# First attention of an early-fusion embedder: the scores' move out of PSUM, the mask and the maximum are done in another way, with new orders on the engines

**Trace summary.** How to read it: one execution, slowest core, us unless ns; L and a number is a source line. 1 busy time by engine, 2 the same in 40 slices (tenths; PEclk the granted TensorE clock), 3 DMA queues, 4 the chain that set the end, 5 groups by cost and what they waited for, 6 DMA issues and landing times. The chain is left out here.

```text
span 1450.1 us, 40446 instructions
## 1 busy us (share of the span) xinstructions
PE 1349.7 (93%) x14425; PEld 1159.6 (80%) x14434; DVE 1075.8 (74%) x2356; ACT 980.6 (68%) x3470; POOL 471.7 (33%) x534
## 2 busy tenths in 40 slices
PE   7799999999489999999998999999999999987887
PEld 6588888887389999999997788888888888875754
DVE  2588888887477777777774577777777777774988
ACT  2499999998347544444445587777777777782965
POOL 4255565444212121212120123222222322223955
PEclk9899999999799999999999999999999999997999
DMA  9101111000200000000000000000000000000002
GB/s 242 50 28 37 38 38 38 29 29 1 79 9 16 7 14 8 14 7 14 7 7 1 2 2 1 0 0 0 0 0 0 0 0 0 0 2 1 0 20 84
DMA packets 17997, 29.93 MB, mean 21 GB/s; under 512 B 3832, under 2 KB 8664, under 8 KB 17816
## 3 DMA queue, kind: packets, MB, share of 16 engines
q1 hardware_dynamic: 15544, 26.13, 6.1%
q0 software_dynamic: 1536, 2.53, 0.6%
q10 hardware_dynamic: 864, 0.59, 0.2%
HBM read 24.27 MB, written 3.74 MB: 19 GB/s over the span
## 5 line engine op out<-in xcount | busy, mean ns | idle before, releaser
L1219 ACT ACTIVATE f_silu<-f_psD 128x228 f32<-128x228 f32 x256 | 92.1, 360 | 176.7 <-PE f_psD L277 175.1
L720 ACT ACTIVATE a_E<-a_E,a_rmax 114x114 f32<-114x114 f32 x512 | 191.9, 382 | 22.9 <-DVE a_rmax L836 22.9
L1349 DVE TENSOR_TENSOR f_hid<-f_silu,f_psW 128x228 f32<-128x228 f32 x256 | 99.6, 389 | 85.4 <-ACT f_silu L1219 68.4
L793 POOL TENSOR_TENSOR a_E<-a_E,a_rinv 114x912 f32<-114x912 f32 x64 | 111.2, 1738 | 143.5 <-DVE a_rinv L857 143.5
L877 DVE TENSOR_TENSOR a_qkT_low<-a_psM,a_qkT_high 128x456 f16<-128x456 f32 (+1 forms) x192 | 119.4, 623 | 38.3 <-ACT a_qkT_high L683 26.6
L793 POOL TENSOR_TENSOR f_x<-f_x,a_rinv 114x912 f32<-114x912 f32 x64 | 108.7, 1709 | 118.4 <-DVE a_rinv L857 118.4
L275 PE MATMUL a_psM<-a_xT_high,a_late_high 128*128 128x228 f16 x512 | 136.1, 266 | 9.3 <-DVE a_qkT_low L877 7.3
L683 ACT ACTIVATE a_qkT_high<-a_psM 128x456 f16<-128x456 f32 (+1 forms) x160 | 87.1, 545 | 84.9 <-PE a_psM L277 78.6
L718 ACT ACTIVATE f_x<-f_x 114x114 f32<-114x114 f32 x512 | 144.0, 288 | 0.0
L275 PE MATMUL f_psU<-f_late_high,f_hid_high 128*114 128x256 bf16 x512 | 142.2, 278 | 1.0 <-DVE H L1369 0.2
L277 PE MATMUL f_psU<-f_late_high,f_hid_low 128*114 128x256 bf16 x512 | 139.8, 273 | 0.0
(11 more groups left out here) (257 smaller groups left out, 4308.3 us busy)
## 6 DMA issues: line engine op xcount, KB each, us to landing
a_next_piece<-f_late_dram SPq DMA_DIRECT2D x16, 256.0 KB, 2.7
a_after_piece<-a_late_dram SPq DMA_DIRECT2D x16, 256.0 KB, 2.9
f_next_piece<-a_late_dram SPq DMA_DIRECT2D x16, 256.0 KB, 2.7
out_dram<-H SPq DMA_DIRECT2D x32, 114.0 KB
f_x<-patches_dram SPq DMA_DIRECT2D x9, 384.0 KB, 11.9
raw_a_qk<-a_qk_dram SPq DMA_DIRECT2D x1, 1024.0 KB, 15.5
tok_W<-tok_W_dram SPq DMA_DIRECT2D x2, 384.0 KB, 4.1
f_x<-f_gate_dram SPq DMA_DIRECT2D x1, 768.0 KB, 4.6
```

The costliest lines, as they stand in the source:

```text
L720: m = act.activation(x, x, ACT.Exp, bias=rmax[d][0:S, n:n + 1], accum_out=total)
L793: pool.tensor_tensor(E[d][0:S], E[d][0:S], rinv[d][0:S, :].unsqueeze(2).to_broadcast([S, 8, S]), ALU.mult).then_inc(scaled, 1)
L1219: act.activation(act_s[j % 2][:].rearrange("p s k -> p (s k)"), psD[j % 2][:, 0:PAIR], ACT.Silu).then_inc(silu_done, 1)
L1349: dve.tensor_tensor(hid[j % 2][:].rearrange("p s k -> p (s k)"), act_s[k][:].rearrange("p s k -> p (s k)"), psW[k][:, 0:PAIR], ALU.mult).t ...
```

**Old kernel.**

- time, median of 2 runs: 1454.25 us (1454.18 to 1454.32)
- profiled execution: 1452.09 us, span 1450.1 us
- mean granted TensorE clock: 0.974
- busy over the span: PE 93%, PEld 80%, VectorE 74%, ScalarE 68%, GpSimd 33%
- first attention, exponentials' line 718: x512, first start 60.3 us, last start 364.1 us

**Task.**

```python
def _L0_attn_ref(hidden_states, w_attn, b_attn, w_proj, b_proj):
    ...
    qkv = hidden_states @ w_attn.T + b_attn
    q, k, v = jnp.split(qkv, 3, axis=-1)
    q, k, v = (split(q), split(k), split(v))            # 16 heads of 16
    w = jnp.einsum('bhnd,bhmd->bhnm', q, k) * jax.lax.rsqrt(float(D))
    w = jnp.where(mask > 0, w, NEG)                      # causal
    w = jax.nn.softmax(w, axis=-1)
    attn = jnp.einsum('bhnm,bhmd->bhnd', w, v)
    attn = attn.transpose(0, 2, 1, 3).reshape(B, S, E)
    return attn @ w_proj.T + b_proj

def reference(...):
    h = ...                                              # 36 patches and a class token, 77 words
    h = h + _L0_attn_ref(_layernorm(h, axis=-1), ...)
    h = h + _L0_ffn_ref(_layernorm(h, axis=-1), ...)
    h = h + _L1_attn_ref(_layernorm(h, axis=-1), ...)
    h = h + _L1_ffn_ref(_layernorm(h, axis=-1), ...)
    return h
```

**Modification.** In the first attention VectorE moves each duo's scores out of PSUM times the factor plus the mask (`mask_scores`), which frees `psS`; then it takes the negated maximum from SBUF (`largest`), and ScalarE's exponential takes that as bias from a tile, with no factor. The two mask matmuls per duo and the subtraction are gone. `rmax` has four buffers instead of two. The orders of the first attention's steps on TensorE, ScalarE, GpSimd and VectorE, and of the shared banks, are new; TensorE's loop begins after three unrolled slots instead of one. GpSimd's slot is split into one for each attention, and in the second that order is as it was.

```diff
--- before.py
+++ after.py
@@ -368,7 +368,7 @@
 
 
 
-    ident, identb, mask = c["ident"], c["identb"], c["mask"]
+    ident, mask = c["ident"], c["mask"]
     twin = HD == 16
     ROW = 32 if twin else 64
     HPT = P // ROW
@@ -377,8 +377,8 @@
     VN = HEADS * HD
     KO = HEADS // GROUPS
     BLOCKS = 8 // GROUPS
-    SCALE = float(HD) ** -0.5
     NBANK = 4
+    SCALE = HD ** -0.5 if twin else w["exp_scale"][0:S, 0:1]
 
     norm = Norm(name, c, H, sb, sem)
     xn = sb(name + "xn", [P, 2, D], F32)
@@ -391,7 +391,7 @@
         E = [sb(name + f"E{k}", [P, 8, S], F32) for k in range(DUOS)]
     else:
         E = [room[:, k * 8 * S:(k + 1) * 8 * S].rearrange("p (h k) -> p h k", h=8) for k in range(DUOS)]
-    rmax = [sb(name + f"rmax{k}", [P, 8], F32) for k in range(2 if twin else DUOS)]
+    rmax = [sb(name + f"rmax{k}", [P, 8], F32) for k in range(DUOS)]
     rsum = [sb(name + f"rsum{k}", [P, 8], F32) for k in range(DUOS)]
     rinv = [sb(name + f"rinv{k}", [P, 8], F32) for k in range(DUOS)]
     pT = [sb(name + f"pT{k}", [P, 8, S], F32) for k in range(2)]
@@ -405,8 +405,7 @@
         second, second_done = sb(name + "second", [P, 1], F32), sem(name + "second_done")
 
     xn_done = sem(name + "xn_done")
-    scores_done, max_done, sub_done, exp_done = (sem(name + n) for n in ("scores_done", "max_done", "sub_done", "exp_done"))
-    masked_done = None if twin else sem(name + "masked_done")
+    scores_done, masked_done, max_done, exp_done = (sem(name + n) for n in ("scores_done", "masked_done", "max_done", "exp_done"))
     inv_done, scaled, turned, pT_done = (sem(name + n) for n in ("inv_done", "scaled", "turned", "pT_done"))
     filled = [sem(name + f"filled{k}") for k in range(NBANK)]
     copied = [sem(name + f"copied{k}") for k in range(NBANK)]
@@ -420,8 +419,8 @@
 
 
     if twin:
-        ORDER = [("oT", 0), ("v", 0), ("oT", 1), ("xT", 0), ("proj", 0), ("oT", 2), ("qk", 0), ("qk", 1), ("qk", 2), ("oT", 3),
-                 ("qk", 3), ("proj", 1)]
+        ORDER = [("oT", 0), ("v", 0), ("oT", 1), ("xT", 0), ("oT", 2), ("qk", 0), ("proj", 0), ("oT", 3),
+                 ("qk", 1), ("qk", 2), ("qk", 3), ("proj", 1)]
         BACK = [("oT", 0), ("oT", 1), ("oT", 2), ("oT", 3), ("proj", 0), ("proj", 1)]
     else:
         ORDER = [("v", 0), ("v", 1), ("v", 2), ("oT", 1), ("v", 3), ("proj", 0), ("xT", 0), ("xT", 1), ("oT", 2),
@@ -506,12 +505,9 @@
                     return
                 s = d // 2
                 if d == 0:
-                    wait_copied(pe, (before(p), ("qk", QK_USES - 1) if p.first or not twin else ("proj", 1)))
+                    wait_copied(pe, (before(p), ("qk", QK_USES - 1)))
                 if not (p.first and d == 0):
-                    pe.wait_ge(sub_done if twin else masked_done, p.val(DUOS, d))
-                for e in range(2 if twin else 0):
-                    pe.matmul(psS[0:S, 4 * e:4 * e + 4, 0:S], identb[0:S, 0:S], mask[0:S], start=True, stop=False,
-                              skip_group_check=True)
+                    pe.wait_ge(masked_done, p.val(DUOS, d))
                 high, low = qkT[p.p0 % 2]
                 passes = ((low, high), (low, low)) if twin else ((high, high), (high, low), (low, high))
                 for i in range(4):
@@ -519,8 +515,7 @@
                         for e in range(2):
                             tile, row = head_place(i, 2 * (d % 2) + e)
                             m = pe.matmul(psS[0:S, 4 * e + i, 0:S], a[row:row + ROW, tile, s], b[row:row + ROW, QT + tile, s],
-                                          start=(n == 0 and not twin),
-                                          stop=(n == len(passes) - 1 and (i == 3 or not twin)), skip_group_check=True)
+                                          start=(n == 0), stop=(n == len(passes) - 1), skip_group_check=True)
                 m.then_inc(scores_done, 1)
 
             def turn(p, d, back=False):
@@ -611,19 +606,19 @@
                 shared(p, "oT", 0)
                 scores(p, 0)
                 shared(p, "v", 0)
+                turn(p, 2, back=True)
                 shared(p, "oT", 1)
-                turn(p, 2, back=True)
                 scores(p, 1)
                 shared(p, "xT", 0)
-                shared(p, "proj", 0)
+                turn(p, 3, back=True)
                 shared(p, "oT", 2)
-                turn(p, 3, back=True)
                 scores(p, 2)
                 shared(p, "qk", 0)
+                shared(p, "proj", 0)
+                shared(p, "oT", 3)
                 shared(p, "qk", 1)
+                scores(p, 3)
                 shared(p, "qk", 2)
-                scores(p, 3)
-                shared(p, "oT", 3)
                 turn(p, 0)
                 shared(p, "qk", 3)
                 shared(p, "proj", 1)
@@ -660,7 +655,7 @@
                 turn(p, 1)
 
             slot = slot16 if twin else slot64
-            run_slots(pe, slot)
+            run_slots(pe, slot, head=3 if twin else 1)
             slot(END)
 
         @block.scalar
@@ -711,13 +706,10 @@
             def exps(p, d):
                 if ended(p):
                     return
-                act.wait_ge(sub_done if twin else max_done, p.val(DUOS, d + 1))
+                act.wait_ge(max_done, p.val(DUOS, d + 1))
                 for n in range(8):
                     x, total = E[d][0:S, n, :], rsum[d][0:S, n:n + 1]
-                    if twin:
-                        m = act.activation(x, x, ACT.Exp, scale=SCALE, accum_out=total)
-                    else:
-                        m = act.activation(x, x, ACT.Exp, bias=rmax[d][0:S, n:n + 1], accum_out=total)
+                    m = act.activation(x, x, ACT.Exp, bias=rmax[d][0:S, n:n + 1], accum_out=total)
                 m.then_inc(exp_done, 1)
 
             def next_high(p):
@@ -732,19 +724,19 @@
 
             def slot16(p):
                 copy_out(p, "oT", 0)
+                next_high(p)
                 copy_out(p, "v", 0)
+                pT_copy(p, 2, back=True)
                 copy_out(p, "oT", 1)
-                pT_copy(p, 2, back=True)
-                next_high(p)
                 copy_out(p, "xT", 0)
                 exps(p, 0)
+                copy_out(p, "oT", 2)
                 pT_copy(p, 3, back=True)
+                copy_out(p, "qk", 0)
                 exps(p, 1)
-                copy_out(p, "qk", 0)
-                copy_out(p, "oT", 2)
                 copy_out(p, "qk", 1)
+                copy_out(p, "oT", 3)
                 exps(p, 2)
-                copy_out(p, "oT", 3)
                 copy_out(p, "qk", 2)
                 pT_copy(p, 0)
                 copy_out(p, "qk", 3)
@@ -805,21 +797,30 @@
 
             norm.root(pool, Pair(0))
 
-            def slot(p):
+            def slot16(p):
+                if not (p.last or ended(p)):
+                    norm.root(pool, p.shift(1))
+                scale_rows(p, 3, back=True)
+                if late and not ended(p):
+                    split.low(pool, p, late["split"])
+                scale_rows(p, 0)
+                gathered(p)
+                gather(p, 0)
+                scale_rows(p, 1)
+                gather(p, 1)
+                scale_rows(p, 2)
+
+            def slot64(p):
                 if not (p.last or ended(p)):
                     norm.root(pool, p.shift(1))
                 scale_rows(p, 3, back=True)
                 scale_rows(p, 0)
-                gathered(p)
-                gather(p, 0)
-                if late and not ended(p):
-                    split.low(pool, p, late["split"])
                 scale_rows(p, 1)
-                if final and not p.first:
+                if not p.first:
                     final["norm"].root(pool, p.shift(-1))
                 scale_rows(p, 2)
-                gather(p, 1)
-
+
+            slot = slot16 if twin else slot64
             run_slots(pool, slot, head=13 if words else 1)
             slot(END)
 
@@ -828,26 +829,15 @@
             def largest(p, d):
                 if ended(p):
                     return
-                if twin:
-                    dve.wait_ge(scores_done, p.val(DUOS, d + 1))
-                    dve.tensor_reduce(rmax[d % 2][0:S, :], psS[0:S, :, 0:S], AX.X, ALU.max).then_inc(max_done, 1)
-                else:
-                    dve.wait_ge(masked_done, p.val(DUOS, d + 1))
-                    dve.tensor_reduce(rmax[d][0:S, :], E[d][0:S], AX.X, ALU.max, negate=True).then_inc(max_done, 1)
+                dve.wait_ge(masked_done, p.val(DUOS, d + 1))
+                dve.tensor_reduce(rmax[d][0:S, :], E[d][0:S], AX.X, ALU.max, negate=True).then_inc(max_done, 1)
 
             def mask_scores(p, d):
                 if ended(p):
                     return
                 dve.wait_ge(scores_done, p.val(DUOS, d + 1))
-                dve.scalar_tensor_tensor(E[d][0:S], psS[0:S, :, 0:S], w["exp_scale"][0:S, 0:1],
+                dve.scalar_tensor_tensor(E[d][0:S], psS[0:S, :, 0:S], SCALE,
```

(39 more changed lines are left out.)

**After the run.** Slower: a run takes 3.8% more time than it did.

| | before | after |
|---|---|---|
| time, median of 2 runs | 1454.25 us (1454.18 to 1454.32) | 1509.16 us (1506.07 to 1512.25) |
| ratio, 95% interval | | 1.0378 [1.0286, 1.0469] |
| span of the profiled execution | 1450.1 us | 1504.3 us |
| mean granted TensorE clock | 0.974 | 0.952 |

The account below looks back on a forecast made before the run. The prediction took ScalarE as the bound in the first attention: 17.9 + 3.0 = 20.9 us per pair, plus 0.1 to 0.2 us idle. Sixteen pairs at about 1.6 us more are 26 us: 1480 us, range 1467 to 1492.

Parts of the forecast that it names:

- The bias costs 0.093 us per exponential: First attention, ScalarE: exponentials every 0.37 us instead of 0.28, so 32 x 0.093 = 3.0 us more per pair.
- ScalarE becomes the bound: First attention: ScalarE needs 20.9 us where the pair now takes 19.5, so it sets the pace.
- ScalarE's work of 20.9 us per pair: First attention: 17.9 us of work per pair before, plus 3.0 us for the bias.
- The new orders leave ScalarE 0.1 to 0.2 us idle per pair: First attention: enough other work lies between each exponential and its inputs that ScalarE idles only 0.1 to 0.2 us per pair.
- upper side: First attention: waits between engines leave ScalarE another 0.5 us idle per pair, giving 1488 us; no separate chance given.
- TensorE's saving turns into waiting: First attention: eight mask matmuls fewer per pair save TensorE at most 2.9 us, which becomes waiting for ScalarE.
- the 1435 us: First attention: if tiles, not bias, lengthen exponentials, ScalarE binds at about 18.3 us per pair; no separate chance given.
- VectorE's two passes for two: First attention, VectorE: two passes over the scores are swapped for two of much the same length.

**Why the prediction was wrong: the price of the bias was right, the idle time of ScalarE was not.**

**The main cause.** Two things made the changed kernel 54.9 us slower (1509.16 against 1454.25 us), and each was shown by taking it away. One is the bias: with the exponentials' bias left out of the changed kernel (the maximum is still formed, but not subtracted) it took 1461.38 us, 8.4 us above the kernel before beside it. The other is a collision that the new orders make: VectorE writes the next pair's normalized rows while GpSimd rescales duo 3, the last of the four score blocks of the pair before, and splits a weight piece. With GpSimd made to wait for the rows, and nothing else changed, the kernel took 1466.12 us, 13.2 us above the kernel before. With both edits it took 1429.82 us, 23.1 us below. So bias and collision hide a gain that the rest of the change brings.

**The bias costs 0.093 us per exponential: right.** The prediction read the price from the second attention, where exponentials with a bias follow each other every 0.37 us against 0.28 us. In the changed kernel it is 0.37 us; in the kernel before, with only a bias of zeros added, the median exponential grew from 287 to 383 ns and the kernel to 1475.46 us (ratio 1.0160 [1.0142, 1.0177]). The Trainium skill says in "ScalarE: Activation LUTs", section "What ACT_TABLE_LOAD costs", that each pointer operand from a tile adds about 93 ns to an activation; 0.373 less 0.280 us between starts agrees. That ScalarE becomes the bound by it came true only without the collision, where it was busy for all of 240 us; in the changed kernel itself it was busy 212.66 us of the same stretch.

**ScalarE's work of 20.9 us per pair: 0.5 us too high for the new orders.** It was worked out as busy time before, 17.9 us, plus 3.0 us. With GpSimd kept off the rows ScalarE was busy without a break (240.00 of 240 us), and a pair took 20.4 us. With the old orders and a bias of zeros it did take 20.87 us. Where the 0.5 us went was not tried; part of it may be that busy time counts the whole record of an operation that begins after a wait, while the records of operations that follow each other directly overlap. Taken alone this term made the forecast too high, not too low.

**The new orders leave ScalarE 0.1 to 0.2 us idle per pair: wrong, and this is the step that failed.** In a pair of 23.8 us ScalarE waited 2.02 us for the transposed rows and 1.19 us for the first projection, 3.2 us together; over the stage the two come to 30.9 + 15.4 = 46.3 us, where the kernel before had 4.9 + 6.5 = 11.4 us. The prediction gave no row for its 0.1 to 0.2 us, and even its upper side allowed only another 0.5. It looked at each engine's amount of work and found GpSimd's unchanged. It did not ask what GpSimd does at the moment when VectorE writes the rows.

- *First link.* The change moves the reciprocal of duo 3 ahead of the rows on VectorE. Before, GpSimd could not start its rescaling until the rows were written (rows from 213.63 for 0.88 us, rescaling at 215.01). After, it starts 0.14 us ahead of them (215.93 and 216.07), and the weight piece is next. The two row operations then take 3.13 us instead of 0.88, and each ends 0.28 us behind one of GpSimd's. The Trainium skill describes such a lock in "SBUF — State Buffer", section "Who interferes with whom": a VectorE instruction with two SBUF inputs contends with a GpSimd instruction that reads SBUF, the port pair that they share is an exclusive lock, and the order of issue decides who blocks. The rows (two inputs in SBUF) agree; the maximum, one input in SBUF, agrees too: it took 1.10 us at 231.12, against 1.09 on average, while GpSimd rescaled from 230.18 to 231.89.
- *Second link.* TensorE waited 1.80 us for the rows. Behind that gap the granted clock was 0.52, mostly 1.2 GHz, from 221 to 226 us, and the first projection, which runs there, reached ScalarE 1.19 us late. With the collision taken away the clock was 1.00 between 100 and 340 us, though TensorE was only 212.97 us busy of 240; with the bias taken away and the collision left it was 0.92. So the collision lowered the clock, and ScalarE's longer work did not. The changed kernel's own trace parts the loss: from 80 to 126 us the collision was there and the clock still 1.00, ScalarE did not wait for the first projection, and a pair took 22.2 us. Against the 20.4 us without the collision that is 1.8 us for the delay; the other 1.6 us of the pair of 23.8 came with the low clock. Why the clock held after those gaps and fell after the later ones is not shown.

**TensorE's saving turns into waiting: right with the bias, and the gain is there without it.** With the bias and no collision TensorE waited for ScalarE's copies (12.6 us between 180 and 350 us, ahead of its transposes) and the kernel was 0.9% slower than before. With neither, a pair took 18.06 us and the kernel was 1.6% faster (ratio 0.9839 [0.9823, 0.9856]), close to the 1435 us that the prediction named for a ScalarE without the longer exponential.

**VectorE's two passes for two: right.** They took 1.09 us each, where the two before took 1.11 and 1.09.

**What to carry to other kernels.**

When a change reorders engines, do not only add up each engine's work: for each VectorE operation with two inputs in SBUF on a chain that others wait for, look at what GpSimd does in the same microsecond, and which wait kept it away before. An operation that the diff does not touch but whose duration trebles is the mark to look for in the profile. An operand from a tile is a price per instruction, so 32 short exponentials per pair pay it 32 times. What ScalarE had free takes up a part of it: in the kernel before, 3.0 us more work per pair made the pair 20.87 - 19.53 = 1.3 us longer.

**What the runs showed of the hardware beyond what was expected.**

A gap of 1.80 us on TensorE was followed by about 5 us at little over half clock, and one of 1.91 us earlier in the same trace was followed by 1.00. With GpSimd kept off the rows, TensorE idled 27.0 us of 240 by its records, none of its gaps longer than 1.14 us, and the clock stayed at 1.00. And in that run, where ScalarE never idled, the records of its exponentials grew to a median of 486 ns while they still started every 0.37 us:

```profile
L712 ACT ACTIVATE f_x<-f_x,a_rmax x512: 374/486/550, 58.0 to 377.9; 114x114 f32<-114x114 f32 x171
```

On a full engine the time between starts is the price, not the length of a record.
